# Constant products at four idle places of TensorE, and a third attention that makes keys and queries before its two-pass tables

**Profile.** One profiled execution on the slowest core, in us unless ns is written; L12 is line 12 of the kernel. 1 busy time (PEld: TensorE's weight loads), 2 busy tenths in 40 slices (PEclk: granted clock), 3 DMA queues, 4 the chain that ended last, 5 costly groups with the idle time before them and its releaser, 6 DMA issues.

```text
span 1876.2 us, 21082 instructions
## 1 busy us (share of the span) xinstructions
PE 1643.7 (88%) x8794; PEld 1177.4 (63%) x8794; DVE 1023.8 (55%) x1327; ACT 504.7 (27%) x743; POOL 579.2 (31%) x370
## 2 busy tenths in 40 slices
PE   8879989997899599999989999997879576688998
PEld 2254368884588277777777777776454344447887
DVE  6987652234534545546455454555440566466666
ACT  4220020005312132323233232331012565540010
POOL 4827622113443123313133131320120233372121
PEclk9979899998999788999999999998889788799999
DMA  2000041002000210101101011002001111210000
GB/s 114 1 1 1 0 158 50 19 1 118 12 1 1 91 55 23 57 1 57 34 23 34 23 57 34 1 1 100 38 1 22 24 24 24 108 65 6 12 12 17
DMA packets 17872, 66.47 MB, mean 35 GB/s; under 512 B 1425, under 2 KB 9745, under 8 KB 13169
## 3 DMA queue, kind: packets, MB, share of 16 engines
q1 hardware_dynamic: 17776, 65.12, 10.0%
HBM read 58.82 MB, written 2.10 MB: 32 GB/s over the span
## 4 chain that ended last, share of the span: by engine, by line
PE 65%; DVE 18%; POOL 8%; issue 4%; ACT 3%; DMA 1%; SPq 0%; DVEq 0%; ACTq 0%; POOLq 0%
PE banks L270 40%; PE banks L264 19%; POOL arena L1521 3%; DVE arena L1365 2%; POOL arena L1955 2%; PE banks L1789 2%; DVE arena L1857 2%; PE banks L392 2%; DVE arena L435 1%; DVE arena L234 1%; POOL w_lo L2231 1%; POOL arena L1526 1%; POOL grouped_split L1540 1%; ACT arena L1455 1%; ACT arena L1454 1%
## 5 line engine op out<-in xcount | busy, mean ns | idle before, releaser
L270 PE MATMUL banks<-grouped_split 128*128 128x512 f32 x1536 | 390.6, 408 | 11.7 <-DVE grouped_split L1393 8.4
L270 PEld LDWEIGHTS banks<-grouped_split 128*128 128x128 f32 x1536 | 291.7, 195 | 79.2 <-DVE grouped_split L1393 9.4
L1521 POOL TENSOR_TENSOR arena<-arena,grouped 128x512 f32<-128x512 f32 x80 | 105.0, 1317 | 402.0 <-ACT arena L1455 402.0
L270 PE MATMUL banks<-experts_split 128*128 128x512 f32 (+1 forms) x792 | 180.0, 389 | 1.9 <-DVE experts_split L620 1.9
L270 PEld LDWEIGHTS banks<-experts_split 128*128 128x128 f32 (+1 forms) x792 | 146.1, 185 | 35.1 <-DVE experts_split L617 2.1
L1361 DVE TENSOR_TENSOR arena<-banks,grouped 128x512 f32<-128x512 f32 x80 | 54.6, 683 | 169.7 <-ACT arena L1455 169.7
L1365 DVE TENSOR_TENSOR arena<-arena 128x512 f32<-128x512 f32 x80 | 88.4, 1105 | 64.5 <-POOL arena L1521 63.7
L264 PE MATMUL banks<-dense 128*32 128x64 f32 (+4 forms) x1738 | 88.5, 307 | 38.6 <-ACT dense L1892 10.9
L264 PEld LDWEIGHTS banks<-arena 128*128 128x128 f32 x624 | 94.4, 215 | 28.5 <-issue 19.1
L264 PE MATMUL banks<-arena 128*128 128x64 f32 (+1 forms) x624 | 104.1, 319 | 8.5 <-DMA arena<-in_c 6.5
L648 DVE SCALAR_TENSOR_TENSOR arena<-banks,experts,arena 128x512 f32<-128x512 f32 x64 | 47.8, 750 | 111.3 <-PE banks L270 111.3
(11 more groups left out here) (276 smaller groups left out, 3008.4 us busy)
## 6 DMA issues: line engine op xcount, KB each, us to landing
grouped<-in_attn SPq DMA_DIRECT2D x16, 1024.0 KB, 5.0
experts<-in_expert SPq DMA_DIRECT2D x8, 1024.0 KB, 4.9
dense<-in_w SPq DMA_DIRECT2D x2, 3584.0 KB, 11.9
linear<-in_ffn SPq DMA_DIRECT2D x1, 4096.0 KB, 15.0
grouped<-in_attn SPq DMA_DIRECT2D x8, 512.0 KB, 3.6
dense<-arena SPq DMA_DIRECT2D x16, 256.0 KB, 4.5
dense<-in_attn SPq DMA_DIRECT2D x1, 3072.0 KB, 12.5
arena<-in_c SPq DMA_DIRECT2D x2, 1024.0 KB, 6.2
```

Source lines behind the costliest of these rows:

```text
L270: s = pe.matmul(dst, lhsT=lhsT[i], rhs=rhs[j], start=(k == 0 and x == 0), stop=(k == n - 1 and x == 2))
L1521: g_.tensor_tensor(rot, rot, f(SIN + h * HALF, HALF), ALU.mult).then_inc(rot_sin.sem, 1)
```

**Timings so far.**

| what | value |
|---|---|
| time, median of 3 runs | 1878.28 us (1871.68 to 1878.3) |
| the profiled execution: its own time, its span | 1877.51 us, 1876.2 us |
| mean granted TensorE clock over the span | 0.933 |
| busy: TensorE, VectorE, ScalarE, GpSimd | 1643.7, 1023.8, 504.7, 579.2 us |
| granted clock 105 to 110, 110 to 115, 115 to 120 us | 1.00, 0.76, 0.50 |
| granted clock 610 to 615, 615 to 620, 630 to 635 us | 0.93, 0.50, 0.50 |
| granted clock 650 to 655, 655 to 660, 660 to 665 us | 1.00, 0.66, 1.00 |
| granted clock 675 to 680, 680 to 690, 690 to 700 us | 0.92, 0.53, 1.00 |
| granted clock 1301 to 1305, 1305 to 1308, 1316 to 1320 us | 0.85, 0.50, 1.00 |
| granted clock 1362 to 1366, 1366 to 1370, 1374 to 1378 us | 0.91, 0.50, 0.81 |

**Task.**

```python
def _L2_xattn_ref(query, key, value, position_ids, src_mask, Wq, Wk, Wv, Wo):
    H, KVH, D, GROUPS, MAX_POS = 32, 8, 128, 4, 512
    q = (query @ Wq).reshape(nb, q_len, H, D).transpose(0, 2, 1, 3)
    k = (key @ Wk).reshape(nb, q_len, KVH, D).transpose(0, 2, 1, 3)
    v = (value @ Wv).reshape(nb, q_len, KVH, D).transpose(0, 2, 1, 3)
    cos_t, sin_t = _rope_tables(MAX_POS, D, 10000.0)
    cos, sin = cos_t[position_ids][:, None], sin_t[position_ids][:, None]
    q = q * cos + _rotate_half(q) * sin
    k = k * cos + _rotate_half(k) * sin
    ...
    scores = jnp.where(src_mask[:, None] == 0, -1e9, q @ k.T / sqrt(D))
    x = softmax(scores) @ v
    return x.reshape(nb, q_len, H * D) @ Wo

x = x + _L0_xattn_ref(_layernorm(x), ctx, ...)   # first attention
x = x + _L0_ffn_ref(_layernorm(x), ...)
x = x + _L1_xattn_ref(_layernorm(x), ctx, ctx)
x = x + _L1_ffn_ref(_layernorm(x), ...)
x = x + _L2_xattn_ref(_layernorm(x), ctx, ctx, pos, mask, ...)   # third attention
x = x + _L2_ffn_ref(_layernorm(x), ...)
x = x + _L3_xattn_ref(_layernorm(x), ctx, ctx, ...)              # fourth attention
x = x + _L3_ffn_ref(_layernorm(x), ...)
```

**Change tried.** A helper issues products of constants whose result nobody reads. It is called at four places: after the first attention's sums (22 products), ahead of the third attention (16, once the last reader of bank 7 is done), ahead of the third feed-forward layer (15) and ahead of the fourth attention (18). In the third attention the loads come in another order, the table gets its own place, table and one-hot columns are fp32r with the table split into high and low (two passes in place of one fp32 product), and TensorE makes both key tiles and two query tiles before the tables; ScalarE and VectorE have their copies and splits in a matching order.

```diff
+def stay_busy(m, pe, b, n):
+    for _ in range(n):
+        mm(pe, m.bank[:, b, 0:256], m.const("ident"), m.A[:, CONST:CONST + 256])
...
@@ attn0, tensor
             s.then_inc(sum_mm.sem, 1)
+        stay_busy(m, pe, 7, 22)
         pe.wait_ge(*selt_done(1))
...
@@ ffn1
+    m.rows_read = lat_out(NT)
...
@@ attn2
+    STG_ROPE = STG_KV + 1024
+    hot = m.buf("attn2_hot", XT, 4 * N, F32R)
+    ropes = [m.buf(f"attn2_rope_{n}", C + 2048 + 1024 * i, 1024, F32R) for i, n in enumerate(("hi", "lo"))]
     def sync(sp):
         sp.wait_ge(*start)
-        m.load(sp, STG_KV, dram["rope"], rope_in)
         sp.dma_start(f(POS, N).bitcast(I32), dram["pos"]).then_inc(pos_in.sem, 16)
+        group_load(sp, 0, 2048, 3072, STG_KV, kv_in)
+        group_load(sp, 0, 0, 2048, STG_Q, q_in)
+        m.load(sp, STG_ROPE, dram["rope"], rope_in)
         sp.dma_start(f(MK, N).bitcast(I32), dram["mask"]).then_inc(mask_in.sem, 16)
-        group_load(sp, 0, 0, 2048, STG_Q, q_in)
-        sp.wait_ge(*rope_mm(4))
-        group_load(sp, 0, 2048, 3072, STG_KV, kv_in)
         group_load(sp, 0, 3072, 5120, STG_O, o_in)
     def tensor(pe):
+        pe.wait_ge(*m.rows_read)
+        stay_busy(m, pe, 7, 16)
         pe.wait_ge(*start)
...
-        pe.wait_ge(*pos_set(4))
-        pe.wait_ge(*rope_in(16))
-        for j in range(2):
-            for h in range(2):
-                for c in range(MAXPOS // P):
-                    s = mm(pe, bank[:, 4 + 2 * j + h, :], f(STG_KV + c * 2 * D2 + j * D2, D2),
-                           f(XT + c * N + h * HALF, HALF), c, MAXPOS // P)
-                s.then_inc(rope_mm.sem, 1)
-        pe.wait_ge(*rope_out(4))
         pe.wait_ge(*xlo(NT))
...
+        def positions():
+            pe.wait_ge(*rope_lo(1))
+            for c in range(MAXPOS // P):
+                pe.wait_ge(*pos_set(c + 1))
+                for j in range(2):
+                    for h in range(2):
+                        for x in range(2):
+                            s = pe.matmul(bank[:, 4 + 2 * j + h, :], lhsT=ropes[x][:, c * 2 * D2 + j * D2:][:, 0:D2],
+                                          rhs=hot[:, c * N + h * HALF:c * N + (h + 1) * HALF], start=c + x == 0,
+                                          stop=(c == MAXPOS // P - 1 and x == 1))
+                        if c == MAXPOS // P - 1:
+                            s.then_inc(rope_mm.sem, 1)
         pe.wait_ge(*kv_in(16))
         k_rows(0, 0)
         k_rows(0, 1)
         pe.wait_ge(*wq_lo0(1))
-        for q in range(QH2):
-            q_rows(0, q, 0)
+        q_rows(0, 0, 0)
+        q_rows(0, 1, 0)
+        positions()
+        q_rows(0, 2, 0)
+        q_rows(0, 3, 0)
     def vector(v):
...
-        v.wait_ge(*mask_in(16))
+        v.wait_ge(*wq_hi(1))
+        v.tensor_tensor(wqs[1], f(STG_Q, LQ), wqs[0].bitcast(F32), ALU.subtract).then_inc(wq_lo0.sem, 1)
+        v.wait_ge(*rope_hi(1))
+        v.tensor_tensor(ropes[1][:, :], f(STG_ROPE, 1024), ropes[0][:, :].bitcast(F32), ALU.subtract).then_inc(rope_lo.sem, 1)
         v.wait_ge(*pos_in(16))
-        (the three operations that make the mask: moved behind the one-hot columns)
         (the four operations that make the positions: as before)
         for c in range(MAXPOS // P):
-            v.tensor_scalar(f(XT + c * N, N), f(POS, N), m.const("posid")[:, c:c + 1], None,
+            v.tensor_scalar(hot[:, c * N:(c + 1) * N], f(POS, N), m.const("posid")[:, c:c + 1], None,
                             ALU.is_equal).then_inc(pos_set.sem, 1)
+        v.wait_ge(*mask_in(16))
+        (the three operations that make the mask)
         v.wait_ge(*rope_out(4))
-        v.wait_ge(*wq_hi(1))
-        v.tensor_tensor(wqs[1], f(STG_Q, LQ), wqs[0].bitcast(F32), ALU.subtract).then_inc(wq_lo0.sem, 1)
     def scalar(act):
...
+        act.wait_ge(*q_in(16))
+        act.activation(wqs[0], f(STG_Q, LQ), ACT.Copy).then_inc(wq_hi.sem, 1)
+        act.wait_ge(*rope_in(16))
+        act.activation(ropes[0][:, :], f(STG_ROPE, 1024), ACT.Copy).then_inc(rope_hi.sem, 1)
         for j, to in ((0, COS), (1, SIN)):
             for h in range(2):
                 act.wait_ge(*rope_mm(2 * j + h + 1))
                 act.activation(f(to + h * HALF, HALF), bank[:, 4 + 2 * j + h, :], ACT.Copy).then_inc(rope_out.sem, 1)
-        act.wait_ge(*q_in(16))
-        act.activation(wqs[0], f(STG_Q, LQ), ACT.Copy).then_inc(wq_hi.sem, 1)
...
@@ ffn2, tensor
+        stay_busy(m, pe, 6, 15)
         pe.wait_ge(*start)
...
@@ attn3, tensor
+        stay_busy(m, pe, 7, 18)
         pe.wait_ge(*start)
```

More of the change, by code:

```diff
@@ L1161, in attn2 @@
     start = m.end
+    hot = m.buf("attn2_hot", XT, 4 * N, F32R)
+    ropes = [m.buf(f"attn2_rope_{n}", C + 2048 + 1024 * i, 1024, F32R) for i, n in enumerate(("hi", "lo"))]
+    rope_hi, rope_lo = m.sem("attn2_rope_hi"), m.sem("attn2_rope_lo")
     xs = [r(XTS + x * DC * N, DC * N, DC, N) for x in (0, 1)]
@@ L1335, in vector @@
                             xs[0][:, :, t * P:(t + 1) * P].bitcast(F32), ALU.subtract).then_inc(xlo.sem, 1)
-        v.wait_ge(*mask_in(16))
+        v.wait_ge(*wq_hi(1))
+        v.tensor_tensor(wqs[1], f(STG_Q, LQ), wqs[0].bitcast(F32), ALU.subtract).then_inc(wq_lo0.sem, 1)
+        v.wait_ge(*rope_hi(1))
+        v.tensor_tensor(ropes[1][:, :], f(STG_ROPE, 1024), ropes[0][:, :].bitcast(F32), ALU.subtract).then_inc(rope_lo.sem, 1)
         v.wait_ge(*pos_in(16))
-        m.own(v, v.tensor_scalar(f(MNEG, N), f(MK, N).bitcast(I32), 0.0, None, ALU.is_equal))
-        m.own(v, v.tensor_scalar(f(MK, N), f(MNEG, N), -1.0, 1.0, ALU.mult, ALU.add))
-        v.tensor_scalar(f(MNEG, N), f(MNEG, N), NEG / scale2, None, ALU.mult)
         m.own(v, v.tensor_copy(f(POS, N), f(POS, N).bitcast(I32)))
@@ L1345, in vector @@
         for c in range(MAXPOS // P):
-            v.tensor_scalar(f(XT + c * N, N), f(POS, N), m.const("posid")[:, c:c + 1], None,
+            v.tensor_scalar(hot[:, c * N:(c + 1) * N], f(POS, N), m.const("posid")[:, c:c + 1], None,
                             ALU.is_equal).then_inc(pos_set.sem, 1)
+        v.wait_ge(*mask_in(16))
+        m.own(v, v.tensor_scalar(f(MNEG, N), f(MK, N).bitcast(I32), 0.0, None, ALU.is_equal))
+        m.own(v, v.tensor_scalar(f(MK, N), f(MNEG, N), -1.0, 1.0, ALU.mult, ALU.add))
+        v.tensor_scalar(f(MNEG, N), f(MNEG, N), NEG / scale2, None, ALU.mult)
         v.wait_ge(*rope_out(4))
-        v.wait_ge(*wq_hi(1))
-        v.tensor_tensor(wqs[1], f(STG_Q, LQ), wqs[0].bitcast(F32), ALU.subtract).then_inc(wq_lo0.sem, 1)
         def rotary(u):
```

**Effect.** The edit saved 0.88% of the run time.

The kernel after takes 1861.43 us (median of 6 runs, 1859.58 to 1865.67), the kernel before 1879.03 us (median of 6, 1871.68 to 1884.78). The ratio is 0.9912 with a 95% interval of 0.9888 to 0.9936: 0.9% faster, where 1.3% was forecast. The profiled execution of after took 1865.45 us, with a span of 1864.2 us and a mean granted clock of 0.943 (0.933 before).

What follows compares the result with a forecast made beforehand. The prediction took TensorE to bound the kernel (1643.7 us busy of 1876.2). Gains of 17.7, 3.4, 2.0, 2.6 and 0.3 us sum to 26.0, minus 0.5 for small collisions: 1853 us, range 1845 to 1862.

Steps and rivals of the forecast that it cites:

- The opening's term: Third attention's opening: weights there at 627 us, group 0 starting at 660 instead of 677.7 us, a gain of 17.7 us.
- the 2 us added for half clock: Third attention's opening: 2 us added after the last rotation near 658 us for half clock in a sparser stretch, giving 660.
- the term of the four series of constant products: Four places: constant products fill idle times, the clock stays at 1.00, saving 3.4, 2.0, 2.6 and 0.3 us.
- First attention: 22 constant products take 9.5 of 11.52 us idle; half of the time spent slow is saved, 3.4 us.
- Ahead of the third attention: 16 constant products give only 0.3 us, as VectorE paces there.
- Third feed-forward layer: 15 constant products take 6.5 of 8.25 us idle and save 2.0 us; ScalarE's copies pace the rest.
- Fourth attention: 18 constant products take 7.7 of 9.45 us idle; half of the time spent slow is saved, 2.6 us.
- The rival: Third attention's eight groups each get one more half-clock stretch, about 5 us, ending at 1893 us; slower by over 0.5%: 0.02.

Runs made afterwards that it cites:

- the order alone: The whole change, fp32r two-pass tables included, without any of the constant products: 1859.7 us, ratio 0.9886 against the kernel before.

**Why the gain came, and why it was smaller than forecast.**

**The main cause of the outcome** is the third attention's opening. With its new order and two-pass tables alone, and no constant product anywhere, the kernel took 0.9886 of the time before (0.9864 to 0.9908), and the whole change 0.9912 (0.9888 to 0.9936). In the traces the opening, from the first turning product to group 0, went from 58.93 to 41.96 us. Before, four things stood one behind the other: VectorE's mask and one-hot work (8.20 us), the fp32 table products (15.47), the wait for the key weights that are loaded into the tables' place (3.89), then keys and four query tiles. Now keys and two query tiles run beside VectorE's work, the weights are there, and the table products take 5.95 us on the chain with 2.06 us of copies behind them. In return the rotations behind them grew from 3.34 us (674.38 to 677.72) to 13.45 (648.50 to 661.95).

**The opening's term held, with one part too small.** The prediction laid keys, two query tiles, 32 short table products and the remaining rotations one behind the other and came to group 0 at 660 us, a gain of 17.7 us. It began at 661.95 us, in a trace that ran 1.20 us late by then, so 16.97 us were gained. The two-pass form is some 6.3 us of it: with the tables as one fp32 product per block in the new order the opening took 50.48 us, 8.5 more, of which 2.2 lie ahead of the tables, where the two kernels don't differ and that trace had a stretch at half clock. That the sum came within 0.7 us is in part luck. The prediction put 11 us between the table products (647) and the last rotation (658), and it was 15.5 (646.42 to 661.90); products that ended 1.8 us sooner than forecast, counted with the late trace, and the 2 us added for half clock covered most of that. Those 2 us were not spent on half clock: keys ran at full clock (7.13 us), and while the clock was at 0.57, from 650 to 654 us, the chain ran through the other engines. It was again at 0.50 from 662 to 674, in group 0, where the prediction counted nothing: group 0 took 29.03 us to its first turning of weights (661.95 to 690.98), against 26.61 before (677.72 to 704.33).

**The step that failed** is the term of the four series of constant products: "with under 2.5 us left it should stay at 1.00", worth 3.4 + 2.0 + 2.6 + 0.3 = 8.3 us. Alone on the kernel before they gave a ratio of 0.9987 (0.9971 to 1.0003), 2.4 us by its middle; together with the new order they gave nothing that can be seen (0.9912 with them, 0.9886 without). Place by place:

- First attention, 3.4 us forecast. The clock fell all the same, 0.9 us after the real products began (121.0 us), and they had as much half clock as before, about 10 us. The stretch up to the first feed-forward layer took 116.00, 117.05, 116.04 and 119.13 us in the four kernels with the 22 products, 117.06 in the mean, and 120.56, 120.36, 119.54 and 117.64 us in the four without, 119.53 in the mean. That is 2.5 us, with an overlap; the size was roughly right and the mechanism wrong, since the first slow stretch only moved and later ones came at other places. The Trainium skill, "TensorE: Matmul & The Clock Gate", section "A second HAM failure mode: psum-queue depth-cycling", describes a kernel whose clock goes back and forth between half and full as TensorE is idle for short times between groups of products. The trace is in keeping with it: idle times of 2.02, 0.73 and 0.19 us lie ahead of and between these groups and the clock was at 0.50. It doesn't prove it, as the fall came ahead of the 0.73 and the 0.19 us.
- Ahead of the third attention, 0.3 us forecast: 0.5 us measured, 41.96 us of opening with the 16 products against 42.44 without.
- Third feed-forward layer, 2.0 us forecast: this one was gained where it was expected, 18.97 to 19.24 us against 21.30 to 21.32 (and 20.10 in one trace without the 15 products). But the next stretch at 0.50 begins as long behind the start of the turning as before (15.7 and 15.8 us), so with the rows done sooner more of it meets the dense products: 6.9 us (1312.22 to 1319.1) against 4.7 (1329.80 to 1334.5). They took 41.60 us against 40.53, so 1.3 of the 2.34 us are left.
- Fourth attention, 2.6 us forecast: nothing in the traces. From its first product to the turning behind it, TensorE worked for 45.77 us before and 45.66 after. The prediction took the first products for work that the clock paces. They aren't: the first four groups took 1.8 us each at half clock and at full clock alike. With only these 18 products added, the kernel took 1.0002 of the time before (0.9979 to 1.0025), an interval that alone would leave room for 2.6 us, and its last part 505.83 us against 505.87.

ScalarE's copies of these groups in the kernel after show it; each starts when its group is done (start us, us, engine, line, what, [idle before <- releaser]):

```profile
1355.94 0.60 ACT L1896 ACTIVATE dense<-banks 128x512 f32<-128x512 f32 x1 [41.02 <-PE banks L264]
1357.70 0.60 ACT L1896 ACTIVATE dense<-banks 128x512 f32<-128x512 f32 x1 [1.16 <-PE banks L264]
1359.51 0.60 ACT L1896 ACTIVATE dense<-banks 128x512 f32<-128x512 f32 x1 [1.22 <-PE banks L264]
1361.33 0.60 ACT L1896 ACTIVATE dense<-banks 128x512 f32<-128x512 f32 x1 [1.22 <-PE banks L264]
1362.22 0.60 ACT L1896 ACTIVATE dense<-banks 128x512 f32<-128x512 f32 x1 [0.29 <-PE banks L264]
```

And the granted clock of the same stretch (third number from the right):

```profile
1354.00:1356.00 2.00, 2.00 (x10) 1.85 (x10) 2.00 (x4) 0.06 (x1) 1.74 (x2) 1.00 0.04 8
...
1358.00:1360.00 2.00, 2.00 (x11) 2.00 (x11) 2.00 (x3) 0.79 (x2) 2.00 (x3) 0.50 0.00 0
1360.00:1361.30 1.30, 1.30 (x8) 1.22 (x8) 1.30 (x2) 0.11 (x1) 1.30 (x2) 0.98 0.00 0
```

The copies are 1.76, 1.81 and 1.82 us apart, and then 0.89 us. In the three gaps the clock was at 0.70, 0.50 and 0.85. The cleanest view is the trace of the kernel before with the four series, where the clock was at 1.00 throughout (copies, then stretches):

```profile
1365.99 0.60 ACT L1882 ACTIVATE dense<-banks 128x512 f32<-128x512 f32 x1 [1.16 <-PE banks L264]
1367.80 0.60 ACT L1882 ACTIVATE dense<-banks 128x512 f32<-128x512 f32 x1 [1.22 <-PE banks L264]
1369.61 0.60 ACT L1882 ACTIVATE dense<-banks 128x512 f32<-128x512 f32 x1 [1.22 <-PE banks L264]
1370.51 0.60 ACT L1882 ACTIVATE dense<-banks 128x512 f32<-128x512 f32 x1 [0.29 <-PE banks L264]
...
1366.00:1368.00 2.00, 2.00 (x10) 1.85 (x9) 2.00 (x3) 0.78 (x2) 2.00 (x3) 1.00 0.00 0
1368.00:1370.00 2.00, 2.00 (x13) 1.87 (x13) 2.00 (x2) 0.78 (x2) 2.00 (x3) 1.00 0.00 0
...
1378.20:1380.10 1.90, 1.90 (x10) 1.79 (x11) 0.00 (x0) 0.00 (x0) 0.00 (x0) 1.00 0.00 0
```

1.81 us again. The four slow groups are those whose products read their moving operand's columns in another order (`by_state`, every fourth number; the result is written in plain order); the next ones don't. VectorE is busy beside all four, which would be another explanation. The last row speaks against it: it holds the only other group that reads in this order, and with VectorE idle and the clock at 1.00 this group's eight records take 1.9 us too.

**What the local gains met.** The values (2.5 us), the opening by its 0.5 us and the rows with the dense products (1.3) gave some 4 us by these means, and the kernels show 2.4 us by the middle. From the turning of the third feed-forward layer to the end, all four kernels with the 15 products took 570.9 to 571.5 us, gain of the rows included, and the kernel before, the order alone and the kernel with only the last 18 took 567.6 to 567.7. The longer time arises in unchanged code, where the clock falls in one trace and not in another behind the same idle times (eight records took 3.70 us in one and 6.76 in the other, behind 0.78 and 2.88 us of idle time in both). That the 15 products bring it about is not shown: a kernel without them and without the 18, but with the 16 ahead of the third attention, lost the same time (571.73 us). And each number is that of one execution. It isn't more half clock either: from the fourth attention's first product on, the kernel before with the four series had a granted clock of 0.92 and took 510.19 us, the kernel before alone 0.91 and 505.87; so it seems to count which work a slow stretch meets. Likewise the layers between the first and the third attention, which the diff doesn't touch, took 378.3 to 378.7 us in four of the traces and 381.2 to 383.9 in the other four. What sets the place of a fall stays open.

**The rival** that was named, one more slow stretch in each of eight groups, didn't come: the groups took 630.76 us before and 631.29 after.

**What to carry to other kernels.**

Give the opening of a stage its weights first and run products that depend on nothing else while other engines prepare tables; and split a product with a one-hot operand, which needs only its other operand in high and low, in two passes instead of an fp32 product. Here the order was worth some 10 us and the form some 6, and both could be added up from the rows.

Products of constants that fill an idle time are worth at most what the work right behind them would lose, and here they paid only where that work was dense and paced by the clock, and then in part; look at whether it waits for other engines in turn, and whether its time differs at all between the two levels. The mean granted clock is no measure of success: it rose from 0.933 to 0.947 with a change that gained 2.4 us by the middle of its ratio.

With local effects of 2 to 4 us and unchanged stages that differ by 5 us between the traces of two kernels, cut all traces at the same instructions and compare stages, before a difference of totals is put down to an edit.

**What the runs showed of the hardware.**

- The clock can fall while TensorE works again: 2.4 GHz held over 2.02 us of idle time and fell 0.9 us into the products behind it. In the same code with the same idle times (0.78 and 2.88 us) it fell in some kernels' traces and not in others, and eight records took 3.70 or 6.76 us.
- Products that read their moving operand with a step of four fp32 numbers took 1.8 us a group of 512 columns at either clock, against 0.89 us for the ones in plain order at full clock, with VectorE busy and idle alike. Both kinds write their result in plain order. The Trainium skill, "SBUF — State Buffer", section "Door 1: The DMA port swizzle (why `[64,N]` ≈ `[32,N]`)", states that full bandwidth needs consecutive accesses within a 16-byte line, and that each access that goes on to a new line pays a penalty. The step here is 16 bytes, and the 1.8 against 0.89 us agree. The same passage has 4 fp32 numbers as how far a step is free; by these times a step of four is already beyond it.
- An fp32 product of 512 columns took 13.75/16 = 0.86 us and one in fp32r 0.23 us (start to start) at full clock, so two fp32r passes took about half of one fp32 product.
